# Cross attentions in ten pieces of 128 columns with the maxima ahead of the former tile's sums, and expert weights spread by DMA

**Profile.** The page is one execution under the profiler, slowest core; times in us unless marked ns, Lnnn a source line. Parts: engine busy times, 40 slices in busy tenths (PEclk is TensorE's granted clock), DMA queues, the critical chain, the costliest instruction groups (busy, mean ns, idle before and its releaser), DMA issues. The chain is left out here.

```text
span 2956.3 us, 61250 instructions
## 1 busy us (share of the span) xinstructions
PE 2732.9 (92%) x18503; PEld 2051.5 (69%) x18503; DVE 2247.2 (76%) x4285; ACT 2192.4 (74%) x5763; POOL 1679.4 (57%) x1633
## 2 busy tenths in 40 slices
PE   6886799999999999999999999999996998999998
PEld 3664677777776777677777777677774786666666
DVE  4543989888888888888898888888873545676766
ACT  2442688888888888889888888888882445777775
POOL 2442778777777777777887777777760540010100
PEclk8987899999999999999999999999997998999999
DMA  2324000100001000100010000100001000000000
GB/s 89 128 109 148 11 7 7 49 13 14 6 6 45 22 5 5 49 18 6 6 48 13 13 6 6 45 22 5 5 4 45 1 1 1 1 1 1 0 0 14
DMA packets 60847, 72.04 MB, mean 24 GB/s; under 512 B 11438, under 2 KB 41956, under 8 KB 60644
## 3 DMA queue, kind: packets, MB, share of 16 engines
q1 hardware_dynamic: 60643, 70.07, 7.5%
HBM read 40.68 MB, written 19.92 MB: 21 GB/s over the span
## 5 line engine op out<-in xcount | busy, mean ns | idle before, releaser
L1009 ACT ACTIVATE loc_ex<-loc_sm,loc_mx 128x160 f32<-128x160 f32 (+1 forms) x1536 | 624.5, 411 | 1.4 <-DVE loc_mx L1177 0.9
L1394 POOL TENSOR_TENSOR loc_ex<-loc_ex,loc_rr 128x1024 f32<-128x1024 f32 x192 | 363.6, 1894 | 274.8 <-DVE loc_rr L1151 274.0
L1357 POOL TENSOR_TENSOR loc_qk<-loc_qk,loc_t 128x512 f32<-128x512 f32 x384 | 476.1, 1266 | 26.1 <-DVE loc_t L1120 26.1
L1368 POOL TENSOR_TENSOR loc_qk<-loc_qk,loc_rn 128x512 f32<-128x512 f32 x384 | 398.4, 1068 | 147.2 <-DVE loc_rn L1102 147.2
L744 PE MATMUL banks<-loc_wh,loc_xh 128*128 128x512 f32 x576 | 291.0, 505 | 44.3 <-DVE loc_t L1120 25.7
L955 ACT ACTIVATE loc_sq<-banks 128x512 f32<-128x512 f32 x384 | 225.5, 594 | 116.2 <-PE banks L744 84.1
L1163 DVE TENSOR_TENSOR loc_sm<-banks,cst 128x960 f32<-128x960 f32 (+3 forms) x288 | 286.2, 994 | 21.4 <-PE banks L824 21.4
L972 ACT ACTIVATE loc_pT<-banks 128x512 f32<-128x512 f32 x384 | 226.7, 590 | 97.3 <-PE banks L756 97.2
L1177 DVE TENSOR_REDUCE loc_mx<-loc_sm 128x6 f32<-128x960 f32 (+3 forms) x288 | 287.1, 997 | 9.1
L1009 ACT ACTIVATION_READ_ACCUMULATOR loc_ex<-loc_sm,loc_mx 128x1 f32 x1536 | 293.4, 191 | 0.0
L1118 DVE TENSOR_TENSOR loc_qk<-banks,loc_tab 128x512 f32<-128x512 f32 x384 | 263.3, 686 | 33.5 <-ACT loc_sq L955 30.1
(11 more groups left out here) (250 smaller groups left out, 6411.6 us busy)
## 6 DMA issues: line engine op xcount, KB each, us to landing
A_raw<-L_ffn_Wqkv SPq DMA_DIRECT2D x18, 512.0 KB, 4.1
qkv_high<-A_high SPq DMA_DIRECT2D x18, 512.0 KB, 2.6
qkv_low<-A_low SPq DMA_DIRECT2D x18, 512.0 KB, 2.9
loc_wh<-qkv_high SPq DMA_DIRECT2D x36, 256.0 KB, 3.0
loc_wl<-qkv_low SPq DMA_DIRECT2D x36, 256.0 KB, 3.5
loc_Vb<-loc_V SPq DMA_DIRECT2D x288, 32.0 KB, 1.9
loc_wo<-L_ffn_Wo SPq DMA_DIRECT2D x6, 512.0 KB, 4.3
loc_w<-L_ffn_W SPq DMA_DIRECT2D x6, 341.0 KB
```

What stands on the lines that cost most here:

```text
L1009: last = nc.scalar.activation(ex[:, jt % 2, i, lo:W + P], sm[:, i // 2, i % 2, lo:W + P], ACT.Exp, bias=mx[:, jt % 2, i:i + 1], accum_out= ...
L1357: g.tensor_tensor(x, x, t2[:, s, :, :], ALU.add).then_inc(join_in.sem, 1)
L1368: g.tensor_tensor(x, x, rn[:, jn % 2, at:at + 8].unsqueeze(2).broadcast_to([P, 8, DH]), ALU.mult)\
L1394: g.tensor_tensor(e, e, inv.unsqueeze(2).broadcast_to([P, 8, P]), ALU.mult).then_inc(p_in.sem, 1)
```

**Timings so far.**

- median of 3 runs: 2959.58 us (2957.12 to 2963.34)
- the profiled execution, its own time: 2958.13 us
- its span: 2956.3 us
- busy: TensorE matmuls (PE): 2732.9 us, 92%
- busy: VectorE (DVE): 2247.2 us, 76%
- busy: ScalarE (ACT): 2192.4 us, 74%
- busy: GpSimd (POOL): 1679.4 us, 57%

**Reference program.**

```python
x = x + cross_A(layernorm(x), ctx, mask)    # 16 heads of 8, biases, mask
x = x + local_6_layers(layernorm(x))        # window attention and gated FFN
x = x + cross_C(layernorm(x), ctx)          # 16 heads of 64, one k and v for all heads, causal
x = x + experts(layernorm(x))
# a cross attention, for each sequence
attn = softmax(mask(q @ k.T * scale))       # 512 x 77 for each of 16 heads
out = concat_heads(attn @ v) @ w_o
# experts: 4 rounds over the tokens
for r in range(4):
    top2 = top_k(cur @ Wg[r] + bg[r], 2)
    cw = scatter(softmax(top2))             # tokens x 4 experts
    y_e = gelu(cur @ W1[e] + b1[e]) @ W2[e] + b2[e]
    cur = cur + sum_e cw[:, e] * y_e
```

**Patch.** In both cross attentions the 16 x 77 = 1232 columns of a tile are cut without regard to heads into nine pieces of 128 and one of 80. A tile then has ten transposes in three groups (4, 4, 2), three copies and ten output matmuls; U is laid out in the same ten pieces, built from values masked by head (the first) or from a padded copy of the values (the second). VectorE reads the scores and takes the maximum of tile n ahead of the sum of tile n-1, and GpSimd subtracts ahead of dividing. In the experts the transposed weights are copied whole to one 4 x 512 tile, stored to DRAM and read back four times, each row broadcast to 128 partitions; the spreading matmuls, their copies, and the bias product are gone, and VectorE adds the bias and multiplies in one instruction.

```diff
+HS = H * SK
+CHUNKS = [(i * P, min(P, HS - i * P)) for i in range((HS + P - 1) // P)]
+TURNS = [(0, 4), (4, 4), (8, 2)]
+UJ = [(0, 3), (3, 3), (6, 2), (8, 2)]
...
+        @block.sync
+        def _(sp):
+            def unit(r, b):
+                i = r * B + b
+                sp.wait_ge(gate.free[0], 2 * i + 2)
+                sp.dma_start(o["weights"][b, :, :], cwT[:, :]).then_inc(cw_out, 16)
+                sp.wait_ge(cw_out, 16 * i + 16)
+                sp.sem_inc(cw_seen, 1)
+                wait(sp, y_done, i)
+                for e in range(E):
+                    sp.dma_start(cb[:, e, :], o["weights"][b, e:e + 1, :].broadcast_to([P, S])).then_inc(cb_in[e], 16)
...
-                def spread(e):
-                    bank, q, full, free = gate_c.next()
-                    wait(pe, free, q)
-                    nc.tensor.matmul(bank[:, :], pick[:, e, :], cwh[:, :], start=True, stop=False)
-                    nc.tensor.matmul(bank[:, :], pick[:, e, :], cwl[:, :], start=False, stop=True).then_inc(full, 1)
...
                 hidden(2)
-                spread(0)
-                bank, q, full, free = dl_c.next()
-                wait(pe, free, q)
-                for k, (a, x) in enumerate(((b2h, cwh), (b2h, cwl), (b2l, cwh))):
-                    last = nc.tensor.matmul(bank[:, :], a[:, :], x[:, :], start=(k == 0), stop=(k == 2))
-                last.then_inc(full, 1)
                 outputs(1)
-                spread(1)
                 hidden(3)
-                spread(2)
                 outputs(2)
-                spread(3)
                 outputs(3)
...
-                    dve.wait_ge(sfree, sq + 1)
+                    dve.wait_ge(cb_in[e], 16 * i + 16)
                     dve.wait_ge(full, q + 1)
-                    v.tensor_tensor(part[:, :], bank[:, :], cb[:, e, :], ALU.mult).then_inc(free, 1)
+                    v.scalar_tensor_tensor(out=part[:, :], in0=bank[:, :], scalar=b2[:, e:e + 1], in1=cb[:, e, :],
+                                           op0=ALU.add, op1=ALU.mult).then_inc(free, 1)
...
                     def make_u(g):
...
+                        c0, nc_ = UJ[g]
+
+                        def rows(bank):
+                            for i in range(nc_):
+                                at, w = CHUNKS[c0 + i]
+                                if first:
+                                    parts = [(vv[:, :, :].rearrange("p h s -> p (h s)")[:, at:at + w], woT[:, :])]
+                                else:
+                                    pairs = range(at // (2 * SK), (at + w - 1) // (2 * SK) + 1)
+                                    parts = [(vpad[:, P + at - 2 * SK * p:P + at - 2 * SK * p + w], wo[:, p, :]) for p in pairs]
+                                for k, (lhs, rhs) in enumerate(parts):
+                                    last = nc.tensor.matmul(bank[0:w, i * P:(i + 1) * P], lhs, rhs,
+                                                            start=(k == 0), stop=(k == len(parts) - 1))
...
-                            for i in range(4):
-                                last = nc.tensor.transpose(bank[0:SK, i * P:(i + 1) * P], ex[:, jo, 4 * g + i, :], ident)
+                            e = ex[:, jo, :, :].rearrange("p h s -> p (h s)")
+                            c0, nc_ = TURNS[g]
+                            for i in range(nc_):
+                                at, w = CHUNKS[c0 + i]
+                                last = nc.tensor.transpose(bank[0:w, i * P:(i + 1) * P], e[:, at:at + w], ident)
...
-                            for h in range(4 * g, 4 * g + 4):
-                                last = nc.tensor.matmul(psum[7][:, 0:P], U[:, h, :], pT[:, jo % 2, h, :],
-                                                        start=(h == 0), stop=(h == H - 1))
-                            if g == 3:
+                            c0, nc_ = TURNS[g]
+                            for k in range(c0, c0 + nc_):
+                                w = CHUNKS[k][1]
+                                last = nc.tensor.matmul(psum[7][:, 0:P], U[0:w, k, :], pT[0:w, jo % 2, k, :],
+                                                        start=(k == 0), stop=(k == len(CHUNKS) - 1))
+                            if g == len(TURNS) - 1:
...
                     def step(u, j):
                         S_, b, _, n = stage(u, j, 0)
                         M_, _, jm, m = stage(u, j, 1)
                         O_, bo, jo, o = stage(u, j, 2)
-                        if M_:
-                            dve.wait_ge(ex_done, m + 1)
-                            wait(dve, p_done, m - 1)
-                            chain.link(nc.vector.tensor_reduce(den[:, :], ex[:, jm, :, :], X, ALU.add))
-                            nc.vector.reciprocal(rden[:, jm % 2, :], den[:, :]).then_inc(rd_done, 1)
...
                             nc.vector.tensor_reduce(mx[:, j % 2, :], sm[:, j % 2, :, :], X, ALU.max).then_inc(mx_done, 1)
+                        if M_:
+                            dve.wait_ge(ex_done, m + 1)
+                            wait(dve, p_done, m - 1)
+                            wait(dve, rd_done, m)
+                            chain.link(nc.vector.tensor_reduce(den[:, :], ex[:, jm, :, :], X, ALU.add))
+                            nc.vector.reciprocal(rden[:, jm % 2, :], den[:, :]).then_inc(rd_done, 1)
```

More of the change, by code:

```diff
@@ L182, in experts @@
         rank, tot = sb("moe_rank", [P, NT, E], c), sb("moe_total", [P, NT], c)
-        cwh, cwl = (sb(f"moe_weightsT{m}", [E, S], c, F32R) for m in "hl")
-        b2h, b2l = (sb(f"moe_b2{m}", [E, P], c, F32R) for m in "hl")
-        pick = sb("moe_pick", [E, E, P], c, F32R)
+        cwT = sb("moe_weightsT", [E, S], c)
         cb = sb("moe_spread", [P, E, S], c)
@@ L191, in experts, with body @@
         y_done, self_v = sem("y_done", c), sem("moe_self_v", c)
-        cwh_in, acc_in = sem("cwh_in", c), sem("acc_in", c)
-        gate = Ring(c, nc, "gate", [psum[0]], (2 + E) * B, (2 + E) * B)
+        acc_in, cw_out, cw_seen = sem("acc_in", c), sem("cw_out", c), sem("cw_seen", c)
+        cb_in = [sem(f"cb_in{e}", c) for e in range(E)]
+        gate = Ring(c, nc, "gate", [psum[0]], 2 * B, 2 * B)
         hid = Ring(c, nc, "hid", psum[1:5], E * FC * B, E * FC * B)
         ye = Ring(c, nc, "ye", psum[5:7], E * B, E * B)
-        dl = Ring(c, nc, "dl", [psum[7]], B, B)
         block = c.enter_context(nc.Block())
+        @block.sync
[9 more added lines that the diff above has]
+                    sp.dma_start(cb[:, e, :], o["weights"][b, e:e + 1, :].broadcast_to([P, S])).then_inc(cb_in[e], 16)
+            def body(r):
+                for b in range(B):
+                    unit(r, b)
+            body(0)
+            with sp.Fori(1, R) as r:
+                body(r)
         @block.tensor
         def _(pe):
-            gate_c, hid_c, ye_c, dl_c = gate.cursor(), hid.cursor(), ye.cursor(), dl.cursor()
+            gate_c, hid_c, ye_c = gate.cursor(), hid.cursor(), ye.cursor()
             def unit(r, b):
@@ L249, in unit @@
                 hidden(2)
-                spread(0)
-                bank, q, full, free = dl_c.next()
-                wait(pe, free, q)
-                for k, (a, x) in enumerate(((b2h, cwh), (b2h, cwl), (b2l, cwh))):
-                    last = nc.tensor.matmul(bank[:, :], a[:, :], x[:, :], start=(k == 0), stop=(k == 2))
-                last.then_inc(full, 1)
                 outputs(1)
-                spread(1)
                 hidden(3)
-                spread(2)
                 outputs(2)
-                spread(3)
                 outputs(3)
             def body(r):
-                for cur in (gate_c, hid_c, ye_c, dl_c):
+                for cur in (gate_c, hid_c, ye_c):
                     cur.begin(r)
@@ L302, in unit @@
                 act.wait_ge(full, q + 1)
[L303 to L309, removed]
+                wait(act, cw_out, 16 * i)
+                nc.scalar.activation(cwT[:, :], bank[0:E, :], ACT.Copy).then_inc(free, 1)
                 hidden(2)
-                spread(0)
-                spread(1)
                 hidden(3)
-                spread(2)
-                spread(3)
             def body(r):
@@ L327, in _ @@
             nc.scalar.activation(w1h[:, :, :], w1[:, :, :], ACT.Copy).then_inc(wh_in, 1)
-            nc.scalar.activation(b2h[:, :], b2[:, :], ACT.Copy)
             nc.scalar.activation(w2h[:, :, :, :], w2[:, :, :, :], ACT.Copy).then_inc(wh_in, 1)
@@ L379, in unit @@
                 low(1)
-                bank, q, full, free = gate_c.next()
-                dve.wait_ge(cwh_in, i + 1)
-                v.tensor_tensor(cwl[:, :], bank[0:E, :], cwh[:, :].bitcast(F32), ALU.subtract).then_inc(free, 1)
+                gate_c.next()
                 low(2)
@@ L385, in unit @@
                 for e in range(E):
[L386 to L390, removed]
                     bank, q, full, free = ye_c.next()
-                    dve.wait_ge(sfree, sq + 1)
+                    dve.wait_ge(cb_in[e], 16 * i + 16)
```

(80 more changed lines are left out.)

**Outcome.** The kernel now needs 3.3% less time.

The changed kernel took 2866.45 us (median of 4, 2861.5 to 2869.46) against 2961.46 us for the kernel before (median of 4): a ratio of 0.9669, 95% interval 0.9648 to 0.9691. The profiled execution took 2867.64 us, its span is 2865.5 us, 90.8 us less than before.

What follows compares the result with a forecast made beforehand. TensorE was taken to bound all three changed stretches. Gains of 50 (experts), 36 (first cross attention) and 28 us (second) sum to 114 us, a little rounded down, giving 2848 us, range 2820 to 2884.

Steps and rivals of the forecast that it cites:

- 50 forecast: Experts: 55 us of spreads leave TensorE's path; after a wait of the last outputs, 50 us is counted as the gain.
- 55 us of spreading matmuls: Experts: spreads with the bias product hold TensorE 3.4 us in each of 16 units, 55 us, all on the path.
- about 0.3 us for their low halves: Experts: the last outputs will wait about this long for their low halves once the spreads are gone.
- The DMA route: Experts: store, read back, broadcast has about 7 us before the first product, against landings of 2 to 4 us; should stay hidden.
- 28 forecast: Second cross attention: gain counted as 28 us, since ScalarE's order and the weight splitting keep a part.
- the transposes and output matmuls that leave a tile: Cross attentions: six of sixteen leave each tile, 2.4 us a tile, 38 us for the 16 tiles of each.
- a loop of subtraction, exponential, sum, scores and maximum: Cross attentions: about 8 us, would hold the tile at its present length unless the maximum goes ahead of the former sum.
- 36 forecast: First cross attention: gain counted as 36 us, since ScalarE's order and the weight splitting keep a part.
- TensorE's wait for ScalarE's copies: First cross attention: the new order can also free some of the 26.1 us TensorE waits for the copies.

**Why the prediction was right, and where its terms were off.**

The prediction, 2848 us with a range of 2820 to 2884, put three gains of 50, 36 and 28 us on the experts and the two cross attentions. The change took 2866.45 us against 2961.46 (ratio 0.9669), inside the range.

**Main cause.** TensorE set the pace in the experts, and the spreading and bias matmuls that left its stream are worth the stage's 37.7 us: with just these put back it took 501.3 us, with the change 461.0, before it 498.7. In the cross attentions, 32.1 and 33.1 us shorter, both the smaller number of pieces and the new order shorten the tile. Three runs divide the gain. The changed experts alone gave 38.4 us (ratio 0.9865). The order of VectorE and GpSimd alone gave 24.4 us (ratio 0.9916). With the old order put back into the changed kernel the ratio was 0.9766, so pieces and experts together give 2.3%, and the pieces about 1%, some 30 us; that is the difference to the experts alone, as the pieces were not run by themselves.

**Experts: the mechanism right, the size 50 forecast, 37.7 us measured.** The forecast took 55 us of spreading matmuls off TensorE's stream and put back 5 us of a wait. That the matmuls are the cause is shown by putting just them back, with nothing to read them: the stage took 501.3 us. The term that was mis-sized is the wait that was forecast to follow, "about 0.3 us for their low halves". The trace after shows 25.8 us in 16 units, 1.6 us each, and for another thing: the outputs of expert 3 go into the bank of expert 1, which VectorE frees with expert 1's product, and that product stands in its queue behind the four low halves of expert 3. Before, the last spread lay in that gap (its first matmul started at 2646.86, the outputs at 2647.60, the product ran from 2646.77 to 2647.45), so taking it out uncovered the wait; with the spreads put back it was gone again. With the product moved ahead of the low halves the stage took 450.0 us and TensorE waited for the low halves alone, 13.8 us or 0.9 us a unit, still three times the forecast. A second term was too small and hid part of this: a block of twelve matmuls behind a spread held TensorE for 2.98 us (2636.68 to 2639.66), the same block without one 2.72 us (2597.58 to 2600.30). With 0.2 to 0.26 us for each of three such blocks in a unit the spreads cost, by an estimate from such rows, some 11 us more than the 55. That the stage came as near to 50 us as it did is in part luck.

**The DMA route was hidden, as forecast.** The four broadcasts land in 3.8 us (median), issued 1.5 us after the store. VectorE's product shows no wait for them; the only wait that the trace names ahead of it is 15.4 us for TensorE's outputs.

**Second cross attention: 28 forecast, 33.1 us measured.** The forecast priced the transposes and output matmuls that leave a tile, and said that a loop of subtraction, exponential, sum, scores and maximum, about 8 us, would otherwise hold the tile at its present length. The loop was the right one. Of the 15 distances between tiles nine were 8.2 to 8.5 us before the change. With the pieces but the old order 14 were 8.2 to 8.7 us, and VectorE stood 32.1 us in ten tiles waiting for the exponential ahead of the sum. The step fails for the other six tiles, 9.3 to 12.1 us long before, in which TensorE also prepares a sequence: there the pieces gave something without the order. The short tiles needed both: with the order alone seven of them were 8.0 to 8.1 us, with the whole change 5.9 to 6.0. The mean distance went from 9.3 us to 8.5 with the pieces and the old order and to 7.6 with the whole change. The tiles, at a granted clock of 1.00 before and after, gave 25.1 us (from 140.7 to 115.6, first to last score row), a little less than forecast. The stage gave more because its end, from the last score row to the last addition, went from 22.9 to 15.9 us, which the forecast left out. That it beat the forecast is luck. How much of the end is the pieces and how much the granted clock (0.70 before, 0.89 after) is not separated: with the pieces and the old order it took 15.0 us at 0.77, with the order alone 18.8 us at 1.00.

**First cross attention: 36 forecast, 32.1 us measured.** Here the order counts as much as the pieces: alone it gave 17.1 us, and the pieces with the old order 15.4 us. With the new order TensorE's wait for ScalarE's copies nearly ended (26.1 us before, 4.1 us with the order alone, 31.1 us with the pieces and the old order, 3.7 us with both). The forecast named this wait, but as a side gain without a term of its own in the sum. In its place stands a wait that the forecast did not have: GpSimd now divides a tile after it has subtracted the next, and the transposes waited 32.2 us for that division, where they had no idle time before. It probably kept the stage below 36 us; no run tested that. From the first score row to the last the stage lost 26.9 us (from 182.9 to 156.0, at a clock of 0.90 both times); the other 5.2 us are its end (from 23.3 to 18.1 us), where the granted clock rose from 0.78 to 1.00.

**Not forecast: the local layers lose.** Their instructions are the same, yet they took 2004.8 us against 1994.0. In the six runs made afterwards it was 1994 to 1996 us in both kernels without the new pieces, and 2000 to 2008 us in all four with them. So it goes with the pieces and is no accident of one execution. It is not a wait at the stage's start, for the split weights for instance: about 9.4 of the 10.8 us lie between the first and the last of the 24 output additions of its units (441.0 to 2249.0 us before, 411.6 to 2229.1 after), and 18 of the 23 distances between them are 0.2 to 0.7 us longer. The cause wasn't isolated. By the marks of the span the four stages gave 92.1 us (37.7 + 32.1 + 33.1 - 10.8) where the sum said 114: of the 22 us that are missing 12 are the experts' and 11 the local layers', and the two cross attentions together came out 1 us better than forecast. That last agreement is luck: from first to last score row they gave 52 us of the 64 that were forecast, and 12 us came from their ends, which no term had.

**What to carry to other kernels.**

Before counting a removed instruction in full, ask what it was covering: a spread that fills a gap hides a wait, and the wait comes back when it goes. Cutting work and breaking a loop across engines are two gains, to be sized apart: an order change on VectorE and GpSimd alone was worth 24.4 us, 11.7 of them in the second cross attention, where TensorE showed itself busy for 87.0 of 91 us (2330 to 2421). A busy share that high did not say that the other engines' order was worth nothing. In this kernel a transpose or an output matmul cost the same with 77 rows filled as with 128 (1.04 us for eight transposes, 1.16 us for eight output records), so filling the rows was free on TensorE. When a stage is timed by its ends, look at the clock that was granted there: the end of the first cross attention took 23.3 us at 0.78 and 28.4 us at 0.50 in the same code.

**What the runs showed of the hardware.**

VectorE and GpSimd held each other up over operands in SBUF (the on-chip memory), and the order of their starts decided which one paid. In the kernel before VectorE's last sum of a unit starts first:

```profile
2651.44 0.69 DVE L402 TENSOR_TENSOR yT<-moe_acc,moe_part 128x512 f32<-128x512 f32 x1
2651.47 1.55 POOL L437 TENSOR_TENSOR moe_yh<-yT,ones 128x512 fp32r<-128x512 f32 x1 [26.60 <-PE banks L210]
```

After the change, in this unit GpSimd starts 0.05 us earlier:

```profile
2611.38 1.04 POOL L425 TENSOR_TENSOR moe_yh<-yT,ones 128x512 fp32r<-128x512 f32 x1 [24.36 <-PE banks L232]
2611.43 1.53 DVE L392 TENSOR_TENSOR yT<-moe_acc,moe_part 128x512 f32<-128x512 f32 x1
```

Whoever starts first runs at its own length (0.69 or 1.04 us), and the other takes 1.53 to 1.55 us, some 0.2 us less than the sum of both. The new order makes such meetings in the cross attentions: the masked keys of the second, 0.31 us (median of 4) before, take 1.00 us after and with the new order alone, beside a GpSimd instruction. By the Trainium skill, "SBUF — State Buffer", section "SBUF: two separate sides", the two engines share a port pair that the first to start holds for its whole instruction while the other is blocked; VectorE takes part with two SBUF inputs, against a GpSimd instruction that reads SBUF. The trace agrees but for those 0.2 us, with 1.53 us for 0.69.
